# Cross attention: probabilities times values as three rounded passes instead of one full-precision product, in four of sixteen passes

### What is the reference?

```python
q = (query @ Wq + bq).reshape(B, L, NKV, G, HDIM)
k_, v_ = jnp.split(kv @ Wkv + bkv, 2, axis=-1)
k = k_.reshape(B, Lk, NKV, HDIM)
v = v_.reshape(B, Lk, NKV, HDIM)
scores = jnp.einsum('blkgd,bmkd->bkglm', q, k) * scale
attn = jax.nn.softmax(scores, axis=-1)
o = jnp.einsum('bkglm,bmkd->blkgd', attn, v).reshape(B, L, NHEAD * HDIM)
return o @ Wo + bo
```

### What does the change do?

In pass 3 of layer 0 and passes 1, 3 and 5 of layer 1, PV is no longer one full-precision product. ScalarE makes a rounded copy of the exponentials of each tile (HI, into three slots in turn), GpSimd subtracts it from them in place (LO), and TensorE multiplies in three passes, two steps behind the exponential where it was one. The values of these passes are split once, in the pass before, in pieces of four tiles (VHI on ScalarE, VLO on GpSimd). The other twelve passes keep the full-precision product.

```diff
--- before.py
+++ after.py
@@ -145,6 +145,7 @@
     for g in range(GROUPS):
         h = g + 1
         ahead = h < GROUPS
+        rounded = g in ROUNDED[layer]
         new_keys = ahead and h % per_kv == 0
         new_values = ahead and h % per_pair == 0
         next_values = list(range(value_steps)) if new_values else []
@@ -171,6 +172,10 @@
                 plan += [("EXP", g, i)]
             if scored:
                 plan += [("KEEP", h, k)]
+            if rounded and i < tiles:
+                plan += [("HI", g, i)]
+            if h in ROUNDED[layer] and i % 3 == 2 and i // 3 < chunks:
+                plan += [("VHI", h, i // 3), ("VLO", h, i // 3)]
             if i + 1 < tiles:
                 plan += [("SUB", g, i + 1)]
             if i == 1:
@@ -181,9 +186,11 @@
                 plan += [("TOTAL", g)]
             if scored:
                 plan += [("MAX", h, k)]
+            if rounded and 2 <= i <= tiles + 1:
+                plan += [("PV", g, i - 2)]
             if 1 <= i <= tiles:
                 plan += [("SUM", g, i - 1)] if ahead or i <= POOL_TILES else []
-                plan += [("PV", g, i - 1)]
+                plan += [("LO", g, i - 1)] if rounded else [("PV", g, i - 1)]
             if g and 1 <= i <= 4:
                 plan += [("WO", g - 1, i - 1)] if i > 2 else []
                 plan += [("XADD", g - 1, i - 1)]
@@ -231,6 +238,10 @@
     "SUB": {"subs": 1},
     "EXP": {"exps": 1},
     "SUM": {"sums": 1},
+    "HI": {"hi": 1},
+    "LO": {"lo": 1},
+    "VHI": {"hi": 1},
+    "VLO": {"lo": 1},
     "PV": {"pv": 1},
     "HOLD": {"held": 1},
     "SUMT": {"work": 1, "e_turned": 1},
@@ -243,7 +254,10 @@
 
 
 
+ROUNDED = ((3,), (1, 3, 5))
 STEPS = {
+    "piece_steps": [("x_hi", 82), ("s_hs_ready", 16)],
+    "rest_steps": [("x_lo", 82), ("s_skip", 16)],
     "pe_steps": [("m_latent", 1), ("m_aT_full", 2), ("e_means", 1), ("e_logits", 1), ("e_chosen", 1),
                  ("s_dt_full", 1), ("s_cb_full", 2), ("f_logits", 1), ("f_rT_full", 1), ("f_scales", 2),
                  ("f_out_full", 2)],
@@ -346,6 +360,12 @@
         top = place("top", [P, 512])
         total = place("total", [P, 512])
         stat = place("stat", [P, 8])
+        p_lo = place("p_lo", [P, SLOTS, 512], F32R, at=scores_base)
+        v_hi = place("v_hi", [P, 17, P], F32R, at=attn_base + 17 * 256 * 4)
+        v_lo = place("v_lo", [P, 17, P], F32R, at=attn_base + 17 * 384 * 4)
+        p_hi0 = place("p_hi0", [P, 4, P], F32R, at=pt_base)
+        p_hi1 = place("p_hi1", [P, 4, P], F32R, at=wk_base - 2048)
+        p_hi2 = place("p_hi2", [P, 4, P], F32R, at=norm_base)
         bias_q = place("bias_q", [P, NHEAD])
         bias_k = place("bias_k", [P, 8])
 
@@ -590,6 +610,15 @@
             def unit(self, e):
 
                 return e[1] * self.tiles + e[2]
+
+            def rounded_slot(self, u):
+
+                if self.layer == 0:
+                    return (p_hi0, p_hi1, p_hi2)[u % 3][:]
+                return (p_hi0, ctx_hi[:, :, CTX:KMAX], ctx_lo[:, :, CTX:KMAX])[u % 3][:]
+
+            def value_tiles(self, j):
+                return slice(4 * j, min(4 * j + 4, self.tiles))
 
             def work_bank(self, t):
 
@@ -750,6 +779,16 @@
                     elif kind == "PV":
                         g, tile = e[1:]
                         u = self.unit(e)
+                        if g in ROUNDED[self.layer]:
+                            pe.wait_ge(self.sem("lo"), t.at("lo"))
+                            if tile == 0 and g > 1:
+                                pe.wait_ge(self.sem("held"), self.before.get("held", 0) + g - 1)
+                            hi = self.rounded_slot(u)
+                            lo = p_lo[:, u % SLOTS, :].rearrange("p (h n) -> p h n", h=4)
+                            three_passes(pe, banks[:, OUT_BANKS[g % 2], :].rearrange("p (h n) -> p h n", h=4),
+                                         [(v_hi[:, tile, :], v_lo[:, tile, :], hi, lo)], start=(tile == 0),
+                                         stop=(tile == self.tiles - 1)).then_inc(self.sem("pv"), 1)
+                            return
                         pe.wait_ge(self.sem("exps"), self.before.get("exps", 0) + u + 1)
                         if g % self.per_pair == 0 and tile % 2 == 0:
                             pe.wait_ge(self.sem("v_out"), value_done[tile // 2])
@@ -848,6 +887,19 @@
                         s = scores[:, self.unit(e) % SLOTS, :]
                         act.wait_ge(self.sem("subs"), self.before.get("subs", 0) + self.unit(e) + 1)
                         nc.scalar.activation(s, s, ACT.Exp).then_inc(self.sem("exps"), 1)
+                    elif kind == "HI":
+                        u = self.unit(e)
+                        act.wait_ge(self.sem("exps"), self.before.get("exps", 0) + u + 1)
+                        if u >= 3:
+                            act.wait_ge(self.sem("pv"), self.before.get("pv", 0) + u - 2)
+                        nc.scalar.activation(self.rounded_slot(u), scores[:, u % SLOTS, :].rearrange(
+                            "p (h n) -> p h n", h=4), ACT.Copy).then_inc(self.sem("hi"), 1)
+                    elif kind == "VHI":
+                        act.wait_ge(self.sem("v_out"), t.at("v_out"))
+                        act.wait_ge(self.sem("pv"), self.before.get("pv", 0) + (e[1] - 1) * self.tiles)
+                        k = self.value_tiles(e[2])
+                        nc.scalar.activation(v_hi[:, k, :], values[:, k, P:2 * P], ACT.Copy
+                                             ).then_inc(self.sem("hi"), 1)
                     elif kind == "HOLD":
                         act.wait_ge(self.sem("pv"), t.at("pv"))
                         if e[1]:
@@ -1022,6 +1074,18 @@
                             pool.wait_ge(self.sem("sums"), t.at("sums"))
                             ins = nc.gpsimd.tensor_tensor(total[:], total[:], s, ALU.add)
                         ins.then_inc(self.sem("sums"), 1)
+                    elif e[0] == "LO":
+                        u = self.unit(e)
+                        pool.wait_ge(self.sem("hi"), t.at("hi"))
+                        nc.gpsimd.tensor_tensor(p_lo[:, u % SLOTS, :].rearrange("p (h n) -> p h n", h=4),
+                                                scores[:, u % SLOTS, :].rearrange("p (h n) -> p h n", h=4),
+                                                self.rounded_slot(u).bitcast(F32), ALU.subtract
+                                                ).then_inc(self.sem("lo"), 1)
+                    elif e[0] == "VLO":
+                        pool.wait_ge(self.sem("hi"), t.at("hi"))
+                        k = self.value_tiles(e[2])
+                        nc.gpsimd.tensor_tensor(v_lo[:, k, :], values[:, k, P:2 * P], v_hi[:, k, :].bitcast(F32),
+                                                ALU.subtract).then_inc(self.sem("lo"), 1)
 
                 self.walk(visit)
```

### What did one profiled run look like?

One profiled execution on the slowest core, in us unless ns is written; L12 is line 12 of the kernel. 1 busy time (PEld: TensorE's weight loads), 2 busy tenths in 40 slices (PEclk: granted clock), 3 DMA queues, 4 the chain that ended last, 5 costly groups with the idle time before them and its releaser, 6 DMA issues.

```text
span 1212.5 us, 17046 instructions
## 1 busy us (share of the span) xinstructions
PE 1159.4 (96%) x5910; PEld 849.8 (70%) x5910; DVE 748.2 (62%) x1380; ACT 605.2 (50%) x1221; POOL 444.9 (37%) x359
## 2 busy tenths in 40 slices
PE   7999999999999889999999999999999888999998
PEld 6966767876664456896777678767864577887874
DVE  5376585367677573456545754664567667787883
ACT  5364473345555473236333533453345358887872
POOL 0054473335556000006232432343255126565560
PEclk9999999999999999999999999999999989999998
DMA  8012022021016652210202120220017368888810
GB/s 289 1 35 79 6 91 70 1 70 62 18 36 214 210 209 88 70 43 29 70 1 71 35 70 9 81 68 18 9 35 287 128 214 311 291 297 300 289 67 9
DMA packets 73184, 129.72 MB, mean 107 GB/s; under 512 B 6264, under 2 KB 17019, under 8 KB 72844
## 3 DMA queue, kind: packets, MB, share of 16 engines
q1 hardware_dynamic: 73100, 128.63, 31.6%
HBM read 128.29 MB, written 0.33 MB: 106 GB/s over the span
## 4 chain that ended last, share of the span: by engine, by line
PE 87%; DVE 6%; ACT 3%; issue 2%; DMA 1%; POOL 0%; SPq 0%; POOLq 0%; DVEq 0%; ACTq 0%
PE banks L759 18%; PE banks L493 13%; PE banks L494 13%; PE banks L495 12%; PE banks L778 5%; PE banks L688 4%; PE banks L1569 4%; PE banks L1629 4%; PE banks L1609 2%; PE banks L1594 1%; PE banks L1595 1%; PE banks L1599 1%; DVE s_conv L1862 1%; PE banks L1369 1%; PE banks L1386 1%
## 5 line engine op out<-in xcount | busy, mean ns | idle before, releaser
L1023 POOL TENSOR_TENSOR total<-total,scores 128x512 f32<-128x512 f32 x239 | 311.0, 1301 | 259.5 <-ACT scores L850 246.8
L948 DVE TENSOR_TENSOR top<-top,banks 128x512 f32<-128x512 f32 x248 | 170.3, 687 | 221.6 <-ACT scores L845 219.5
L845 ACT ACTIVATE scores<-banks 128x512 f32<-128x512 f32 x264 | 157.3, 596 | 270.6 <-PE banks L495 268.5
L759 PE MATMUL banks<-scores,values 128*128 128x512 f32 x528 | 264.2, 593 | 2.6 <-ACT scores L850 2.6
L850 ACT ACTIVATE scores<-scores 128x512 f32<-128x512 f32 x264 | 165.0, 629 | 65.1 <-DVE scores L964 62.4
L964 DVE TENSOR_TENSOR scores<-scores,banks 128x512 f32<-128x512 f32 x264 | 176.2, 679 | 1.5 <-PE banks L747 1.5
L493 PE MATMUL banks<-q_hi,k_hi 128*128 128x512 f32 x264 | 164.5, 623 | 1.9 <-DVE q_lo L863 1.2
L759 PEld LDWEIGHTS banks<-scores,values 128*128 128x128 f32 x528 | 99.3, 189 | 45.3 <-issue 16.0
L493 PE MATMUL banks<-wv_hi,ctx_hi 128*128 128x256 f32 x392 | 122.6, 313 | 1.9 <-DVE x L1003 1.9
L1806 POOL TENSOR_TENSOR gate_lo<-s_w,gate_hi 128x512 fp32r<-128x512 f32 x64 | 93.4, 1493 | 68.0 <-ACT gate_hi L1749 68.0
L495 PE MATMUL banks<-wv_hi,ctx_lo 128*128 128x256 f32 x392 | 110.7, 282 | 0.0
(11 more groups left out here) (272 smaller groups left out, 1912.5 us busy)
## 6 DMA issues: line engine op xcount, KB each, us to landing
s_w<-s_in SPq DMA_DIRECT2D x36, 1024.0 KB, 5.6
ring<-Wq SPq DMA_DIRECT2D x64, 256.0 KB, 4.4
ring<-Wo SPq DMA_DIRECT2D x64, 256.0 KB, 2.8
s_w<-s_out SPq DMA_DIRECT2D x16, 1024.0 KB, 5.6
m_wo<-m_wo SPq DMA_DIRECT2D x8, 1024.0 KB, 7.5
s_acum<-acum_rows SPq DMA_DIRECT2D x16, 512.0 KB, 5.9
e_w<-e_w SPq DMA_DIRECT2D x6, 1024.0 KB, 11.0
ring<-Wk SPq DMA_DIRECT2D x12, 256.0 KB, 4.0
```

The lines of the kernel that those rows point to most:

```text
L759: pe.matmul(banks[:, OUT_BANKS[g % 2], :], values[:, tile, kv * P:(kv + 1) * P], scores[:, u % SLOTS, :], start=(tile == 0), stop=(tile == ...
L845: nc.scalar.activation(scores[:, u % SLOTS, :], banks[:, u % SCORE_BANKS, :], ACT.Copy).then_inc(self.sem("s_kept"), 1)
L948: ins = nc.vector.tensor_tensor(top[:], top[:], s, ALU.max)
L1023: ins = nc.gpsimd.tensor_tensor(total[:], total[:], s, ALU.add)
```

### What were the times without the change?

| what | value |
|---|---|
| median of three runs | 1213.19 us |
| profiled execution, its own time | 1214.25 us |
| span of its profile | 1212.5 us |
| granted TensorE clock, mean | 0.99 |
| TensorE matmul busy | 1159.4 us (96%) |
| VectorE busy | 748.2 us (62%) |
| ScalarE busy | 605.2 us (50%) |
| GpSimd busy | 444.9 us (37%) |
| TensorE share of the chain that ended last | 87% |

### Faster or slower?

Change in run time: +1.9%.

After the change the kernel takes 1236.77 us (median of 4 runs, 1236.24 to 1239.84), beside 1214.37 us for the kernel before (4 runs). The ratio is 1.0193, with a 95% interval of 1.0169 to 1.0216. The profiled execution has a span of 1238.1 us (before: 1212.5).

What follows compares the result with a forecast made beforehand. TensorE was taken to bound the kernel; 14 x 0.85 - 15 x 0.70 = 1.4 us saved a pass, 5.6 in four (up to 7), 0.2 us of waits a pass, gave 1213.2 - 6 = 1207.2 us, range 1202.5 to 1212.5.

Steps and rivals of the forecast that it cites:

- three rounded passes take 0.70 us on TensorE where the full product takes 0.85: PV product on TensorE: 0.15 us less for each of 65 products in four passes, 9.8 us less work.
- TensorE bounds the kernel: Layer 1 rounded pass: TensorE busy 20.00 of 20.00 us, GpSimd 6.48, so TensorE time saved comes off the end.
- the product's shift by one step gives part of the gain back: Start of a rounded pass: first value projection waits 0.51 us for VectorE's addition; one 0.70 us product lands in counting time.
- 5.6 to 7 us are left in four passes: Four rounded passes: 1.4 us saved in each after the shift, 5.6 us in all, up to 7.
- GpSimd's subtractions fit and cost only 0.2 us of waits a pass: Rounded passes: a 1.49 us subtraction per tile fits on GpSimd; only last steps without keys are tight, 0.2 us a pass.
- 14 us of work in 20: GpSimd in a rounded pass: 6.5 us busy plus five subtractions of 1.49 reaches 14 us in a 20 us stretch.
- splitting the values is three or four short pieces off TensorE's path, at no cost: Passes ahead of the rounded ones: three or four short pieces on GpSimd and ScalarE, off TensorE's path.
- The way to a slower kernel that was named: Rounded passes: VectorE slows GpSimd, products wait some 3 us a pass, ScalarE copies delay score banks; about 1218 us, slower 0.07.
- the 1493 ns taken from the gate's: GpSimd's new subtraction per tile: assumed about 1.49 us, like the gate's subtraction, beside its addition of 1.30.
- the sign: Whole kernel: forecast faster, with chances 0.71 faster, 0.22 within 0.3%, 0.07 slower.

### Why was the prediction wrong?

**The cause of the loss.** The change made the kernel 22 us slower because of what GpSimd's new instructions wait for and where they stand in its order, and not for want of time on GpSimd (44% busy over the span). In the four rounded passes, the subtraction of a tile's probabilities waited for the rounded copy of the next tile. With that wait set to the tile's own copy, and all else left, the passes of layer 1 went from 72.5 to 66.6 us and that of layer 0 from 75.1 to 70.6, which is 22.2 us in the profiled executions. The median fell from 1236.8 to 1216.3 us. In the pass ahead of the rounded one in layer 0, the values' subtraction stood in front of a sum that frees a score slot. It cost 7.9 us: 5.2 came back when it was placed behind the sum, and all of it when it was left out (35.45 us, as before the change). The other 2.7 us go with the pieces too, by their length or by the waits still ahead of them; which of the two is open. Together: 7.7 us gained by the product, 22.2 lost to the late wait, 7.9 lost in the pass ahead, 22.4 us slower.

**That three rounded passes take 0.70 us on TensorE where the full product takes 0.85: right.** The trace after has 0.69 us. That TensorE bounds the kernel held before the change (87% of the chain that ended last) but not after it (66%, GpSimd 13%). The Trainium skill, "FP8 and Floating Point Precision", section "TensorE Precision Notes", says that a true FP32 product is four passes through the array. The traces fit this roughly: 0.85 us for four is 0.21 each, 0.69 for three is 0.23 each.

**That the product's shift by one step gives part of the gain back, as the first value projection waits for VectorE anyway, and that 5.6 to 7 us are left in four passes: right in mechanism, a little low.** With the subtraction waiting for its own copy, that projection of pass 5 in layer 1 stood idle for 1.54 us where it had been 0.51, and a pass of layer 1 was 1.8 us shorter than before the change (66.63 beside 68.43), that of layer 0 2.3 us: 7.7 us in all. (With 0.2 us of waits a pass taken off, 5.6 to 7 us is 4.8 to 6.2; the forecast took 6.)

**That GpSimd's subtractions fit and cost only 0.2 us of waits a pass: wrong, and this is the step that failed.** The waits took 5.9 us in a pass of layer 1 and 4.5 in that of layer 0. I compared amounts: 14 us of work in 20. The amount did fit; one such pass has 40 us of GpSimd work in 72. What counts for the product is when its subtraction may begin and how long until TensorE wants it. The late wait let it begin only behind the score product of the same step, the copy of those scores (0.60 us) and one more rounded copy (0.62 us); then came 1.28 us of work. Where a step has no projection, TensorE gives 1.4 us for this, two products of 0.69. Over the four passes it waited up to 1.2 us at 15 places, 17.8 us in all, and its weight loads up to 1.6 us at 20 places, 25.9 us in all (the two overlap). The wait stood in the diff, `t.at("hi")` on an entry planned behind the next HI, and the prediction never asked what the subtraction waits for.

**That splitting the values is three or four short pieces off TensorE's path, at no cost: wrong, 7.9 us.** I looked at TensorE and not at who needs GpSimd's sums. They are five in layer 0. There the 17 tiles fill the 17 slots, so the score copies wait for the sums with one step of room. Pieces of 1.28 us, each behind a wait on ScalarE of up to 2.9 us, used it up. In layer 1, where there is more room and the steps are longer, the like pieces cost nothing (45.10 us beside 45.07); which of the two spares it was not tried.

**The way to a slower kernel that was named had the right effect and the wrong cause.** It said that VectorE slows GpSimd by a third, that each product then waits for its rest, some 3 us a pass, and that ScalarE's added copies delay score banks. Products did wait for their rest, and a pass of layer 1 was 4.1 us longer than before; but GpSimd was not slowed, and the late wait was the cause. ScalarE's five added copies cost nothing: with them in place and GpSimd's pieces left out, the pass ahead in layer 0 took 35.45 us. GpSimd's additions took 1307 ns on average (1301 before), the new subtractions 1290 to 1293 ns, less than the 1493 ns taken from the gate's. The Trainium skill, "GPSIMD Engine Reference", section "8. Key points", says that GpSimd contends with VectorE instructions that have two SBUF inputs, and that elementwise work is about twice as fast on VectorE. The means did not rise with the change; what contention there may have been before it, no run shows. The second half agrees: the like subtraction of the queries takes VectorE 0.69 us, GpSimd 1.29.

So the sign was wrong, while the gain existed: with the subtraction waiting for its own copy and the values' subtraction behind the sum, the kernel takes 1209.99 us beside 1213.03 us for the kernel before, a ratio of 0.9963 (0.994 to 0.9986).

### What carries over to other kernels?

When work moves to an engine with idle time, the busy share says only whether it fits on average. Write down for each new instruction which event it really waits for, in the order in which the counts are raised, and compare the time from that event to its user with its duration. Then ask who waits for the instructions that now stand behind it: an in-order engine passes a new wait on to all of them, and one that recycles a full ring of buffers has no room for it.

### What did the runs show of the hardware?

Passes that no edit touched moved by 1.7 us between profiled executions, together with the granted clock. Pass 7 of layer 1 took 22.59 us before the change, 20.89 after it, 22.58 with the subtraction waiting for its own copy and 20.88 with the values' subtraction behind the sum as well. That pass in the kernel before and then in the kernel after, by engine. The columns are the stretch and its length, busy us and instructions of TensorE (matmul), its weight loads, VectorE, ScalarE and GpSimd, then the granted clock, the DMA share and GB/s:

```profile
919.50:942.00 22.50, 20.37 (x48) 8.82 (x48) 16.93 (x28) 10.31 (x18) 14.88 (x12) 0.92 0.67 246
```

```profile
944.70:965.60 20.90, 18.72 (x48) 8.16 (x48) 15.92 (x26) 10.32 (x19) 14.85 (x12) 1.00 0.71 264
```

The same 48 matmuls have 20.37 us at a mean granted clock of 0.92 and 18.72 us at 1.00. The dip is a short stay at the lower of the two levels (1.2 of 2.4 GHz), at 923 us in the kernel before:

```profile
923.00:926.00 3.00, 3.00 (x5) 1.35 (x4) 2.88 (x6) 2.09 (x4) 1.88 (x2) 0.50 1.05 388
```

TensorE had been busy for 1.75 of the 3.5 us ahead of it. In the kernel after it was busy for 1.55 of the first 3.3 us of the same pass, and the clock stayed at 1.00. In the kernel after a dip lay elsewhere, between the two cross attentions: there 42 us from 443 us on have a mean clock of 0.92, where the kernel before has 1.00, and the way from the end of the first attention to the end of the first pass of the second took 186.84 us instead of 184.82. Why the dip falls here or there is open. The stretch behind the last pass, which no edit touched either, took 267.5 to 272.5 us in the six profiled executions, at mean clocks from 0.98 (the shortest) to 0.96 (the longest). Such steps of 2 to 5 us belong to a single execution, so a difference of that size is read from the passes that the edit touches, and not from one span.
